# Three subtractions of the split of Delta and dx: VectorE in place of GpSimd

## What was changed

Of Delta's split (`rest_of_delta`) the two subtractions, and of dx's (`rest_of_dx`) the last one, are issued by VectorE after the scans of slots 7, 9 and 12. GpSimd keeps the cast of each. This holds for tiles 1 to 15; tile 0 was split on VectorE already. The functions now take the parts that they are to issue.

```diff
+    DX_LAST = 12
+    DELTA_REST = 7, 9
...
-        def rest_of_delta(eng, st):
...
+        def rest_of_delta(eng, st, parts=(0, 1, 2)):
+
+            for part in parts:
+                if part == 0:
+                    eng.wait_ge(*st.of(delta_cast, OLD))
+                    eng.wait_ge(*st.of(softplus_steps, OLD))
+                    op = eng.tensor_tensor(sp_t[:, :, :], sp_t[:, :, :], delta_parts[:, 0, :, :], ALU.subtract)
+                if part == 1:
+                    eng.wait_ge(*st.of(delta_rest, OLD, 1))
+                    op = eng.tensor_copy(delta_parts[:, 1, :, :], sp_t[:, :, :])
+                if part == 2:
+                    eng.wait_ge(*st.of(delta_rest, OLD, 2))
+                    op = eng.tensor_tensor(delta_parts[:, 2, :, :], sp_t[:, :, :], delta_parts[:, 1, :, :], ALU.subtract)
+                op.then_inc(delta_rest.handle, 1)
+
+        def rest_of_dx(eng, st, parts=(0, 1)):
...
+                if part == 1:
+                    eng.wait_ge(*st.of(dx_last, OLD, 1))
+                    op = eng.tensor_tensor(dx_parts[:, :, 2, :], dx_tok[:, :, :], dx_parts[:, :, 1, :], ALU.subtract)
+                op.then_inc(dx_last.handle, 1)
...
+                if r >= -1 and is_tile(r + OLD) and not first_of_all(st):
+                    for part in (0, 2):
+                        if slot == DELTA_REST[part // 2]:
+                            rest_of_delta(dve, st, (part,))
+                if r >= -1 and is_tile(r + OLD) and not first_of_all(st) and slot == DX_LAST:
+                    rest_of_dx(dve, st, (1,))
...
                 if old:
-                    rest_of_delta(pool, st)
+                    rest_of_delta(pool, st, (1,))
                 carry(st, 0, 1)
...
                 if old:
-                    rest_of_dx(pool, st)
+                    rest_of_dx(pool, st, (0,))
                 carry(st, 1, 0)
```

More of the change, by code:

```diff
@@ L352, in softplus_rest_of_u, with softplus_sum @@
                .then_inc(softplus_steps.handle, 1)
-        def softplus_sum(eng, st):
+        def softplus_sum(eng, st, parts=(0, 1, 2, 3)):
             eng.wait_ge(*st.of(r_made, OLD))
[L357 to L366, removed]
@@ L368, in rest_of_delta @@
-        def rest_of_delta(eng, st):
[L370 to L386, removed]
+            for part in parts:
+                eng.wait_ge(*st.of(softplus_steps, OLD, 1 + part))
+                if part == 0:
+                    op = eng.tensor_tensor(sp_c[:, :, :], sp_c[:, :, :], sp_r[:, :, :], ALU.mult)
+                if part == 1:
+                    op = eng.tensor_tensor(sp_c[:, :, :], sp_ln[:, :, :], sp_c[:, :, :], ALU.subtract)
+                if part == 2:
+                    op = eng.tensor_tensor(sp_t[:, :, :], sp_t[:, :, :], sp_c[:, :, :], ALU.add)
+                if part == 3:
+                    op = eng.tensor_tensor(sp_e[:, :, :], sp_t[:, :, :], xn_t[:, (st.r + OLD) % 2, :, :], ALU.mult)
+                op.then_inc(softplus_steps.handle, 1)
@@ new lines, in rest_of_dx @@
+        def rest_of_dx(eng, st, parts=(0, 1)):
+            for part in parts:
+                if part == 0:
+                    eng.wait_ge(*st.of(dx_rest, OLD))
+                    op = eng.tensor_copy(dx_parts[:, :, 1, :], dx_tok[:, :, :])
+                if part == 1:
+                    eng.wait_ge(*st.of(dx_last, OLD, 1))
+                    op = eng.tensor_tensor(dx_parts[:, :, 2, :], dx_tok[:, :, :], dx_parts[:, :, 1, :], ALU.subtract)
+                op.then_inc(dx_last.handle, 1)
```

## The program it belongs to

```python
xn    = (x - mu) / sqrt(var + EPS) * ln_w + ln_b
dtr, B_ssm, C_ssm = split(xn @ w_xproj)
delta = softplus(dtr @ w_dt + b_dt)
A     = -exp(A_log)
def step(h, inp):                       # over the tokens of a sequence
    dt, bt, xt, ct = inp
    h = exp(dt[..., None] * A) * h + (dt * xt)[..., None] * bt[:, None, :]
    return h, einsum('bdn,bn->bd', h, ct)
x = x + (y + xn_input * Dp) @ w_out     # y: the scan's outputs
s = layernorm(x) @ Win + bin_
g = einsum('btmh,mh->btm', relu(s[..., None] * W1 + b1), W2) + b2
x = x + g @ Wout + bout
```

## Baseline

| | before |
|---|---|
| median of 3 runs | 759.52 us (758.99 to 760.47) |
| the profiled execution's own time | 759.93 us |
| its span on the slowest core, core 1 | 758.1 us |
| spans of the 8 cores | 754.2 to 758.1 us |
| VectorE (DVE) busy | 696.8 us (92%) |
| its scans, L972, 256 of them | 615.8 us, 2431 ns each |
| ScalarE (ACT) busy | 654.4 us (86%) |
| TensorE (PE) busy | 655.7 us (86%) |
| GpSimd (POOL) busy | 559.1 us (74%) |

### Profiler output for the unedited kernel

The page is one execution under the profiler, slowest core; times in us unless marked ns, Lnnn a source line. Parts: engine busy times, 40 slices in busy tenths (PEclk is TensorE's granted clock), DMA queues, the critical chain, the costliest instruction groups (busy, mean ns, idle before and its releaser), DMA issues.

```text
span 758.1 us, 16971 instructions; the slowest of 8 cores (754.2 to 758.1 us)
## 1 busy us (share of the span) xinstructions
PE 655.7 (86%) x6560; PEld 344.1 (45%) x6560; DVE 696.8 (92%) x599; ACT 654.4 (86%) x990; POOL 559.1 (74%) x306
## 2 busy tenths in 40 slices
PE   2455989899898999999899989989999999899895
PEld 2312445454454545444454545445454544444463
DVE  6459999999999999999999999999999999989981
ACT  3468998999999999999989999999999999798933
POOL 8719869797988889797988979798887959602100
PEclk9999999999999999999999999999999999999997
DMA  4332222222222222222222222222221222121000
GB/s 92 82 100 75 54 71 57 60 68 59 77 52 78 60 64 62 64 70 53 82 58 67 60 59 76 55 77 58 72 62 56 63 61 71 39 75 33 25 16 15
DMA packets 72146, 46.95 MB, mean 62 GB/s; under 512 B 56057, under 2 KB 62650, under 8 KB 71994
## 3 DMA queue, kind: packets, MB, share of 16 engines
q1 hardware_dynamic: 70718, 44.62, 21.3%
q10 hardware_dynamic: 1348, 1.25, 0.7%
HBM read 34.11 MB, written 11.73 MB: 60 GB/s over the span
## 4 chain that ended last, share of the span: by engine, by line
DVE 46%; issue 18%; POOL 16%; PE 9%; ACT 8%; SPq 2%; DMA 1%; ACTq 1%; DVEq 0%; POOLq 0%
DVE state L972 39%; POOL sp_t L372 4%; POOL delta_parts_sb L377 4%; POOL delta_parts_sb L375 4%; POOL state L1130 3%; PE y_ps L632 3%; ACT decay L782 3%; ACT hidden L902 2%; PE input_ps L593 2%; PE exponent_ps L574 1%; DMA x_in<-in_x 1%; POOL dx_rows L1145 1%; DVE sp_c L351 1%; SPq L464 1%; ACT delta_parts_sb L848 1%
## 5 line engine op out<-in xcount | busy, mean ns | idle before, releaser
L972 DVE TENSOR_TENSOR_SCAN state<-decay,state 128x1040 f32<-128x1040 f32 x256 | 615.8, 2431 | 11.2 <-ACT decay L782 7.7
L769 ACT ACTIVATE state<-input_ps 128x1024 f32<-128x1024 f32 x248 | 277.4, 1119 | 48.4 <-PE input_ps L593 45.0
L632 PE MATMUL y_ps<-state,c_cols 128*32 128x128 f32 x3968 | 280.9, 411 | 27.8 <-DVE y_tok L988 23.2
L782 ACT ACTIVATE decay<-exponent_ps 128x1024 f32<-128x1024 f32 x252 | 262.2, 1040 | 3.6 <-PE exponent_ps L574 3.2
L574 PE MATMUL exponent_ps<-delta_rows,a_rows 128*128 128x256 bf16 x1008 | 153.8, 275 | 32.9 <-ACT decay L782 32.0
L632 PEld LDWEIGHTS y_ps<-state,c_cols 128*32 128x32 f32 x3968 | 125.2, 119 | 112.0 <-issue 81.2
L593 PE MATMUL input_ps<-dx_rows,b_rows 128*128 128x512 bf16 x504 | 154.9, 390 | 6.7 <-DMA dx_rows<-dx_parts 3.5
L1130 POOL COPY state<-state 128x64 f32<-128x64 f32 x56 | 96.0, 1714 | 75.0 <-DVE state L972 75.0
L574 PEld LDWEIGHTS exponent_ps<-delta_rows,a_rows 128*128 128x128 bf16 x1008 | 87.0, 98 | 107.1 <-ACT decay L782 83.6
L593 PEld LDWEIGHTS input_ps<-dx_rows,b_rows 128*128 128x128 bf16 x504 | 28.9, 98 | 116.8 <-issue 87.2
L342 POOL TENSOR_SCALAR x_ln<-x,moments,rstd 128x256 f32<-128x256 f32 x14 | 67.4, 4814 | 1.5
(11 more groups left out here) (128 smaller groups left out, 566.5 us busy)
## 6 DMA issues: line engine op xcount, KB each, us to landing
b_rows<-b_parts SPq DMA_DIRECT2D x128, 72.0 KB
delta_rows<-delta_parts SPq DMA_DIRECT2D x256, 36.0 KB
dx_rows<-dx_parts SPq DMA_DIRECT2D x124, 72.0 KB
b_parts<-b_parts_sb SPq DMA_DIRECT2D x64, 48.0 KB, 2.0
delta_parts<-delta_parts_sb SPq DMA_DIRECT2D x32, 96.0 KB, 2.6
dx_parts<-dx_parts_sb SPq DMA_DIRECT2D x60, 48.0 KB, 2.0
x_in<-in_x SPq DMA_DIRECT2D x16, 128.0 KB, 2.3
x_res<-in_x SPq DMA_DIRECT2D x16, 128.0 KB, 2.4
```

The lines of the kernel that those rows point to most:

```text
L632: last = mm(y_ps[32 * g:32 * g + 32, 0:P], c_cols[:, kp, t, :], state[:, kp, :, 1 + G * (2 * s + n) + g], start=(s == 0 and n == 0), stop= ...
L769: act.activation(state[:, (k + 1) % 2, :, 1 + 2 * G * s:1 + 2 * G * (s + 1)], filled[:, :].rearrange("p (t d) -> p d t", t=2 * G), ACT.Copy)\
L782: act.activation(decay[:, s % 4, :, 1:W], exponent_of(st, k, s)[:, :].rearrange("p (d t) -> p d t", t=TC), ACT.Exp).then_inc(decay_made.ha ...
L972: dve.tensor_tensor_scan(stretch, decay[:, s % 4, :, :].rearrange("p d t -> p (d t)"), stretch, 0.0, ALU.mult, ALU.add).then_inc(scanned.h ...
```

## Timing with the edit

Run time went up by 1.8%.

| | before | after |
|---|---|---|
| median | 759.82 us (758.99 to 760.47, 4 runs) | 772.84 us (771.75 to 774.68, 4 runs) |
| ratio | | 1.0178, 95% interval 1.0166 to 1.0190 |
| span of the profiled execution, by core | 754.2 to 758.1 us | 767.3 to 769.6 us |

A forecast was written before the change was run, and what follows sets the result against it. The prediction took VectorE to bound the kernel where the change acts: 15 us of added operations, less 8 (y_out wait), 5 (decay gap) and 6 (faster scans), gave -4 us, about 755.5 us, between 746 and 765 us.

The forecast's parts named there:

- VectorE bounds the kernel where the change acts.: In the shown tile VectorE's scans follow almost without a gap; its two regular gaps are 0.48 us and 0.69 us.
- The first subtraction and its wait vanish in VectorE's gap of 0.5 us for decay.: Ahead of VectorE's wait for ScalarE's decay: the gap takes up nearly all of both, about 5 us off over 15 tiles.
- The wait before y_out comes from GpSimd and goes.: VectorE's gap before y_out, behind GpSimd's late bias addition: two 2.5 us steps leave GpSimd, so 8 us come off.
- GpSimd's subtractions slow the scans.: VectorE's scans beside GpSimd's subtractions take 2.48 against 2.32 us; about 0.4 us a tile come back, 6 us.
- 45 operations cost 15 us.: Work added on VectorE: 3 operations in each of 15 tiles at about 0.34 us, 15 us.
- The rival: Scans stay slow from GpSimd's other operations, VectorE's cast wait adds 0.2 us a tile: +5 us; slower by over 0.2%: 0.25.

## Review

### Why the prediction was wrong

It forecast 755.5 us, faster by 4 us; measured was 772.84 us, slower by 13.0 us.

**The cause.** Delta's first subtraction was put behind the scan of slot 7 (of a tile's 16), ahead of VectorE's copy of y_tok (a chunk's scan outputs, 0.28 us). By the kernel's semaphores TensorE can't sum the next chunk's outputs before that copy. On core 4 it waited for it 1.69 us in place of 1.05 us in the second chunk (the second half) of nine of the ten steady tiles, and 2.00 us in the tenth. From there on TensorE works without a gap in that chunk (17.34 us busy in 17.34 us, from 329.26 to 346.60, core 4 before), so that the tile grows by what TensorE starts late, by 0.61 us. In about half of the steady tiles TensorE's granted clock was moreover at its lower level for some 3 us behind the longer wait, which made these tiles 1.12 us longer still.

On core 4 that is 10 x 0.61 + 5 x 1.12 = 11.7 us, what its ten steady tiles lost (431.7 to 443.4 us). Core 4's span grew by 15.4 us (754.2 to 769.6 us). Of the other 3.7 us, 1.6 us lie behind these tiles, where two more waits for y_tok took 1.37 and 1.36 us in place of 0.78 and 0.36 us; 2.1 us lie ahead of them, where cores of the same kernel differ by as much. On core 1 the late start cost less, as its tiles were longer before: 43.46 us with waits of 0.7 and 0.85 us for the copies of both chunks. It went to about 43.75 us, with the lower clock in six tiles, and lost 9.9 us in ten tiles (434.7 to 444.6 us).

With that one subtraction alone on VectorE the kernel took 772.26 us; with all three on VectorE and only the copy of y_tok moved ahead of the first, 759.72 us. The place is the cause, not the work. Why the clock fell in some tiles and not in others stays open.

Point by point:

- *VectorE bounds the kernel where the change acts.* Wrong, and the root of the miss. It was read from 92% of busy time and from scans that follow one another. In the second chunk of a tile TensorE sets the pace on core 4 and the cores like it, and VectorE has room there: with Delta's second and dx's last subtraction on VectorE (0.45 to 0.48 us each there) the kernel took 759.42 us, the time of before. With all three subtractions left out on both engines, and the waits kept, it took 761.82 us, no faster.
- *The first subtraction and its wait vanish in VectorE's gap of 0.5 us for decay.* This step failed. On VectorE alone it nearly held: on core 1 its idle time for decay fell from 7.7 to 3.8 us, where 5 us were forecast, and the new wait for ScalarE's cast was 2.6 us, 0.17 us for each of 15 tiles. But the copy of y_tok stands between the subtraction and that gap, and it feeds TensorE, which waited 1.69 us in place of 1.05 us. The prediction looked for who waits for VectorE's scans and not for who waits for the small copy behind them.
- *The wait before y_out comes from GpSimd and goes.* True for the core that was looked at, core 1, where GpSimd's bias addition ended last and where its three steps of Delta's split (2.77, 2.48 and 2.74 us) are on the chain that ended last. On core 4 before the change the same gap (8.6 us in 12 waits) was a wait for TensorE. With y_tok copied first it shrank, from 12.0 to 4.0 us on core 1, whose ten steady tiles then took 431.7 in place of 434.7 us. But six of the eight cores needed no more than 432.8 us before, and the kernel took 759.72 us all the same. So on core 1 the tiles gave 3 us in place of 8, and the kernel's time gave none.
- *GpSimd's subtractions slow the scans.* About right in size: 6 us were forecast to come back (by the prediction's own 2.48 and 2.32 us two scans give 0.32 us a tile, 5 us and not 6), and on core 4 the scans took 607.9 in place of 617.5 us. With the subtractions left out on both engines they took 612.4 us, so that GpSimd's part is some 5 us; what brought the rest was not tested. It brought the kernel nothing, as these scans weren't what the tile waited for.
- *45 operations cost 15 us.* Too low as work: 425, 705 and 473 ns each, 24.4 us of busy time for the 45 together on core 4, in part because the second subtraction often took 0.88 us beside GpSimd's bias addition. But this work isn't what the kernel lost.
- *The rival*, slower through VectorE's new wait for the cast, named the right place at 764.5 us, but counted 0.2 us a tile on VectorE and nothing on TensorE. Leaving the subtractions out, with an empty instruction in their places, shows what the wait does without them: TensorE's wait for y_tok is 0.30 us longer, and the kernel 2.4 us slower than before by the ratio of 1.0031.

The Trainium skill, "Perfetto Trace Analysis", section "Identifying the Most-Contended Engine", takes the engine with the highest occupancy as the most contended one, to be optimized first. Here that is VectorE with 92%, and the measurement decides otherwise: with three operations more on it in each tile, behind the copy of y_tok, the kernel took 759.72 us, the time of before. (For TensorE that section of the Trainium skill goes by other measures than busy time.) The Trainium skill, "Perfetto Trace Analysis", section "Optimization Strategies", asks instead which engine keeps the matmul engine waiting. The trace agrees: TensorE waited 1.69 us for VectorE's copy, and with the copy moved ahead of the subtraction the 13 us were gone.

### What to carry to other kernels

Read the limit from the chain of waits in the stretch in question, not from the busy share of the whole span: an engine that is 92% busy can have free room in one half of each tile. Look at more than one core: here core 1 waited for GpSimd and core 4 for TensorE at the same line. Before an operation goes between two others, ask who waits for what comes behind it in program order, small copies above all, and put it behind such hand-overs: the same subtraction cost 13 us ahead of a copy of 0.28 us and nothing behind it.

### What the runs showed of the hardware

- The granted clock of TensorE fell to its lower level (a mean of 0.53 over 3.45 us) behind a wait of 1.69 us, but only in 4 to 6 of the ten steady tiles of a core, though the wait was 1.67 to 1.70 us in all of them but one (2.00 us). With the subtractions left out the waits were 1.35 us, and it was so in one tile on two of the eight cores and in none on the others. With y_tok copied first it was so once, behind a wait of 1.28 us for the first chunk's copy (core 2, a mean of 0.54 over 3.50 us; that tile took 44.23 us); behind the waits of up to 1.2 us for the second chunk's copy it was so in no steady tile of any run. The Trainium skill, "TensorE: Matmul & The Clock Gate", section "HAM oscillation — how this bites in real kernels", tells of waits between bursts of matmuls after which the next burst starts at the lower clock; the trace agrees where the clock fell, with 1.03 us for matmuls that take 0.60 us otherwise.
- Not all matmuls slow down with the clock: the 16 matmuls of y_ps right behind the wait took 1.16 us at the lower level (0.50 from 291.75 to 292.80) and 1.14 us at the upper one.
- A subtraction of 128 x 256 elements took VectorE 0.88 us where GpSimd was at an addition of the same size, and 0.45 us with the same operands in the run with y_tok copied first, where that addition started 0.13 us behind it. The cause of the longer time was not tested by itself.
